# Moving the last normalisations and the second routing ahead of the shared layer's gated blocks

## The chip, the cores and the metric

The kernel runs on one core of one Trainium2 chip. The metric is the device time of one execution in microseconds. The kernel before was timed three times: 634.33 us median, 632.7 to 634.37.

## The reference, cut to what matters

The model has three layers. An S4D kernel of length 256 is concatenated with 128 text tokens, which gives `h` of 8 sequences x 384 tokens x 256 features. A retention layer with a feed-forward net follows, then a mixture of experts with a shared expert.

```python
h = jnp.concatenate([ssm(...), txt], axis=1)                  # 8 x 384 x 256
# attention layer, on x = layernorm(h)
sig = sigmoid(x @ W_ret + b_ret); ret = scan(0.5 * s + 0.5 * carry)
h1  = layernorm(x + ret) * ln1_scale + ln1_bias
out = layernorm(h1 + gelu(h1 @ W1 + b1) @ W2 + b2) * ln2_scale + ln2_bias
h = h + out
# mixture of experts, on z = layernorm(h), 3072 tokens, 8 experts, top 2
scores = softmax(z @ gate_w.T); topk_w, topk_idx = top_k(scores, 2)
pos = cumsum(one_hot(topk_idx)) - 1; keep = pos < capacity    # 960 rows per expert
y  = sum over kept experts of topk_w * (silu(z @ we_gate) * (z @ we_up)) @ we_down
sh = (silu(z @ ws_gate.T) * (z @ ws_up.T)) @ ws_down.T
h = h + y + sh
```

## The kernel before, in words

Tokens are worked on in 8 batches of 384 (`SEQ`), numbered 0 to B-1 = 7. Every float32 product is made of three matmuls in the fp32r format: high part x high part, high x low, low x high. An ACT copy makes the high part, a DVE subtraction the low part (`x_low`, `a_low`, `g_low`).

**Order.** Each engine has its own written order; nothing is planned by a tool. The engines meet through semaphores. The attention phase (`attention`) is a software pipeline of 8 steps. Behind it, in the same functions, come hand-written lists in which the last two batches of attention are mixed with the first jobs of the shared layer. These lists then hand over to `route_and_go_on` of the experts phase, of which DVE, ACT and PE each have one.

**What ends attention for a batch t.** DVE takes statistics of the feed-forward rows (`stats_2`, three BATCH_NORM_STATS2) and runs a chain of 16 small instructions, each waiting for the one before (`chain_b`). ACT normalises (`n2_rows`). DVE scales by ln2 (`scaled`, L625), adds into H (`new_h`, L630), takes statistics of H (`stats_z`) and runs the chain again (`chain_a`; once for batches 6 and 7 together). ACT normalises to z (`z_of`), PE turns z to features (`turn_z`, L936), ACT copies it to zT (`z_columns`, L830), PE makes the router's logits (`logits`, L1026), ACT copies them out.

**Routing** is done twice: for batches 0 to 3 in `attention` and for 4 to 7 in `route_and_go_on`. On DVE it is `scores`, `shares` (after an Exp on ACT), `best(0)`, `best(1)`, `weights`, and, after PE has made prefix counts (`places`, L1206 and L1210), `place(0)` and `place(1)` with ten small instructions each (L1186 to L1197). The semaphores `routed` then let POOL start the scatters: 6 indirect DMAs for each batch (L1234), which write token rows from a ring in SBUF to `expert_rows` in HBM. Rows are put into the ring by ACT (`z_staging` for batches 0 to 3, the inner `z_of`, L1580, for 4 to 7). POOL takes the batches in order.

**The shared layer** has jobs 0 to 6 ahead of the experts and job 7 behind. A job has 4 blocks `hidden_s(b, j)` (12 matmuls of 384 columns, L1679 to L1681) and one `down_s(b)` (36 matmuls of 256 columns, L1704 to L1706). Behind each hidden block ACT does `silu`, DVE `gated` (L1443), ACT `a_high`, DVE `a_low`. The PSUM of the blocks has two slots, so a hidden block waits until the `gated` of two blocks earlier is done:

```python
if not first:
    pe.wait_ge(a_ready, blk - 1)
```

Its first block also waits for `x_low` of the job. Behind `down_s(5)`, PE turns the first expert's rows (`turn(0, 0)`, L1732), which waits for the load `xin`; that load is issued by SP (L1367) once all 48 scatters have landed. Then come `down_s(6)` and 16 expert units. ACT stages batches 6 and 7 for the scatter only behind the four blocks of job 4:

```python
if b == IN_DRAIN:
    expert_weights(0, 0)
    z_of(ROUTED_FIRST + 2)
    z_of(ROUTED_FIRST + 3)
```

**Order before, at the place of the change.** On DVE: first routing, residuals, `stats_2(7)`, `chain_b`, then `gated(0, 0)` and so on, with `place(0)` and `place(1)` behind `gated(0, 0)` and `gated(0, 1)`, `scaled`/`new_h`/`stats_z` of batches 6 and 7 between the gated blocks of jobs 0 and 1, `chain_a` behind `gated(1, 1)`. On PE: hidden blocks of job 0, two of job 1, `down(0)`, two more, `turn_z(6)`, `hidden(2, 0)`, `turn_z(7)`, `hidden(2, 1)`, the logits of 6 and 7, then `route_and_go_on`, where `places` stands behind `hidden_s(3, 1)`.

## Time and profile before

| | before |
|---|---|
| median of 3 runs | 634.33 us (632.7 to 634.37) |
| the profiled execution | 634.9 us, of which the span is 633.2 us |
| PE busy | 484.3 us (76%) |
| DVE busy | 431.1 us (68%) |
| ACT busy | 300.4 us (47%) |
| POOL busy | 146.0 us (23%) |
| mean granted TensorE clock | 0.899 |

The span is the time between the first and the last instruction of the profile; the device time of the same execution is 1.7 us longer. Times of the trace are microseconds from the start of the span. PE is the matmul engine, DVE the vector engine, ACT the scalar engine, POOL GpSimd, SP the engine that issues DMAs. A matmul row's duration overlaps with the next one's, so costs on PE are read from start to start. The change acts on 312 to 440 us: attention's last batch ends there, the shared layer's jobs run, and the token rows are scattered for the experts.

### The profile page before, as it was taken

How to read it: one execution, taken by the hardware profiler on the slowest of the kernel's cores; microseconds unless marked ns; L12 is line 12 of the kernel's file. 1: busy time of each engine (PE TensorE's matmuls, PEld its weight loads, DVE VectorE, ACT ScalarE, POOL GpSimd, SP SyncE). 2: the span in 40 equal slices, each digit the busy share in tenths (PEclk: the TensorE clock that was granted, in tenths of full speed). 3: DMA queues.
4: the chain of work that ended last, by engine and by line, in shares of the span. 5: the costliest groups of instructions: out<-in, count | busy, mean ns of one | idle time of the engine just before them, and what ended most of it. 6: DMA issues, size and time to landing. Idle time of an engine off the chain costs nothing.

```text
span 633.2 us, 11864 instructions
## 1 busy us (share of the span) xinstructions
PE 484.3 (76%) x4596; PEld 458.4 (72%) x4596; DVE 431.1 (68%) x1106; ACT 300.4 (47%) x537; POOL 146.0 (23%) x169
## 2 busy tenths in 40 slices
PE   0034551459999999999988898997999999999930
PEld 0023441349999999999987888997998988889830
DVE  4999863665889879779677756643555655556367
ACT  1612112536778768767955555542333443343300
POOL 1000002000000000000002750771035645546600
PEclk9995555668999999999988999999999999999995
DMA  5997225306021033020010320227426444642188
GB/s 137 419 418 265 65 51 162 51 0 175 1 26 26 1 26 26 1 26 1 1 50 20 106 89 2 80 107 161 110 82 172 93 124 124 162 115 56 47 321 278
DMA packets 39194, 66.13 MB, mean 104 GB/s; under 512 B 13940, under 2 KB 30968, under 8 KB 38888
## 3 DMA queue, kind: packets, MB, share of 16 engines
q1 hardware_dynamic: 29496, 49.29, 25.1%
q0 software_dynamic: 8576, 16.01, 11.0%
q8 instruction: 33, 0.54, 0.4%
q10 hardware_dynamic: 1072, 0.15, 0.1%
q14 instruction: 17, 0.14, 0.1%
HBM read 32.69 MB, written 34.44 MB: 106 GB/s over the span
## 4 chain that ended last, share of the span: by engine, by line
PE 40%; DVE 13%; DMA 10%; issue 8%; POOL 8%; ACT 5%; POOLq 0%; DVEq 0%; SPq 0%; ACTq 0%
DMA xin<-expert_rows 7%; PE blocks L947 7%; PE blocks L949 6%; PE blocks L948 6%; POOL expert_out L1413 4%; POOL expert_rows L1234 3%; DVE H L1488 2%; PE blocks L1679 2%; PE blocks L1681 2%; PE blocks L1680 2%; PE rows L942 2%; PE turn L936 2%; PE turn L1732 2%; PE turn L947 1%; DMA ring<-expert_out 1%
## 5 line engine op out<-in xcount | busy, mean ns | idle before, releaser
L1413 POOL DMA_INDIRECT expert_out<-y_out,out_row x64 | 73.5, 1148 | 82.5 <-ACT y_out L1609 65.5
L1234 POOL DMA_INDIRECT expert_rows<-ring,slot_in x48 | 51.8, 1079 | 107.5 <-DVEq L731 73.3
L372 PE MATMUL psK<-pw_re,l 64*32 64x64 f32 x896 | 26.4, 307 | 64.1 <-DVE pw_im L319 38.5
L372 PEld LDWEIGHTS psK<-pw_re,l 64*32 64x32 f32 x896 | 18.1, 139 | 66.6 <-issue 66.6
L1587 ACT ACTIVATE silu_g<-blocks 128x384 f32<-128x384 f32 (+1 forms) x64 | 33.9, 530 | 64.5 <-PE blocks L1681 64.4
L1679 PE MATMUL blocks<-job_x_hi,sh_w 128*128 128x384 f32 x128 | 45.5, 356 | 7.4 <-DVE job_x_lo L1459 5.2
L1679 PE MATMUL blocks<-job_x_hi,ex_w 128*128 128x480 f32 x128 | 49.9, 390 | 0.0
L947 PE MATMUL blocks<-h_hi,w 128*128 128x384 f32 x128 | 45.1, 352 | 5.1 <-DVE w L591 4.6
L1681 PE MATMUL blocks<-job_x_hi,ex_w 128*128 128x480 f32 x128 | 48.9, 382 | 0.0
L1680 PE MATMUL blocks<-job_x_lo,ex_w 128*128 128x480 f32 x128 | 48.7, 380 | 0.0
L549 POOL DMA_DIRECT2D H<-in_ln_bias x8 | 10.5, 1313 | 158.1 <-ACT xn L772 158.1
L1443 DVE TENSOR_TENSOR act_a<-silu_g,blocks 128x384 f32<-128x384 f32 x32 | 17.7, 553 | 42.7 <-ACT silu_g L1587 42.6
L947 PE MATMUL blocks<-g_hi,w 128*128 128x384 f32 x128 | 45.1, 353 | 0.0
L800 ACT ACTIVATE g<-blocks,b 128x384 f32<-128x384 f32 x64 | 37.6, 587 | 14.6 <-PE blocks L949 14.6
L1680 PE MATMUL blocks<-job_x_lo,sh_w 128*128 128x384 f32 x128 | 44.4, 347 | 0.0
L1681 PE MATMUL blocks<-job_x_hi,sh_w 128*128 128x384 f32 x128 | 44.2, 345 | 0.0
L948 PE MATMUL blocks<-h_lo,w 128*128 128x384 f32 x128 | 44.0, 344 | 0.0
L949 PE MATMUL blocks<-h_hi,w 128*128 128x384 f32 x128 | 43.9, 343 | 0.0
L1598 ACT ACTIVATE job_x_hi<-turn 128x960 fp32r<-128x960 f32 x16 | 15.6, 974 | 57.9 <-PE turn L1732 57.9
L949 PE MATMUL blocks<-g_hi,w 128*128 128x384 f32 x128 | 43.0, 336 | 0.0
L948 PE MATMUL blocks<-g_lo,w 128*128 128x384 f32 x128 | 42.8, 335 | 0.0
L1465 DVE TENSOR_TENSOR job_x_lo<-turn,job_x_hi 128x960 fp32r<-128x960 f32 x16 | 18.5, 1157 | 33.1 <-ACT job_x_hi L1598 33.1
(234 smaller groups left out, 1515.9 us busy)
## 6 DMA issues: line engine op xcount, KB each, us to landing
expert_rows<-H SPq DMA_DIRECT2D x10, 816.0 KB, 19.2
xin<-expert_rows SPq DMA_DIRECT2D x8, 1020.0 KB, 7.8
raw<-in_ex_w SPq DMA_DIRECT2D x8, 768.0 KB, 9.5
expert_out<-H SPq DMA_DIRECT2D x7, 816.0 KB, 22.7
H<-in_ln_bias POOLq DMA_DIRECT2D x8, 384.0 KB, 7.4
out<-H SPq DMA_DIRECT2D x8, 384.0 KB, 6.7
raw<-in_raw_w SPq DMA_DIRECT2D x1, 2304.0 KB, 10.4
raw<-expert_out SPq DMA_DIRECT2D x3, 768.0 KB, 10.1
```

What stands on the lines that cost most here:

```text
L372: mm = pe.matmul(psK[32 * j:32 * j + 32, half, k % 4, g * NB:(g + 1) * NB], l4[o][r, slot, col].rearrange("p c a -> p (c a)"), (pw_re, pw_ ...
L800: A.activation(out, psF[:, f % 2, 0:SEQ], ACT.Gelu_apprx_tanh, bias=b1[:, f:f + 1]).then_inc(gelu, 1)
L947: T.matmul(out, w[0][cols_], act_hi, start=first, stop=False)
L948: T.matmul(out, w[0][cols_], act_lo, start=False, stop=False)
L949: return T.matmul(out, w[1][cols_], act_hi, start=False, stop=last)
L1234: G.indirect_dma_start(out=xs[:, :], out_offset=bass.IndirectOffsetOnAxis(ap=slot_in[:, k, b * TB + t:b * TB + t + 1], axis=0), in_=z_stag ...
L1413: G.indirect_dma_start(out=eo[:, :], out_offset=bass.IndirectOffsetOnAxis(ap=out_row[:, e, h * XT + t:h * XT + t + 1], axis=0), in_=y_out[ ...
L1465: V.tensor_tensor(x_lo[q][:], psX[:, :, 0:HALF], x_hi[q][:].bitcast(F32), ALU.subtract).then_inc(xlo_ready, 1)
L1587: A.activation(silu_g[par][:, 0:w], psGU[:, 2 * par, 0:w], ACT.Silu).then_inc(silu_ready, 1)
L1679: T.matmul(out, w[0][at], hi, start=first, stop=False)
L1680: T.matmul(out, w[0][at], lo, start=False, stop=False)
L1681: return T.matmul(out, w[1][at], hi, start=False, stop=last)
```

## The change

It reorders instructions, and changes three waits on PE. Nothing is computed otherwise.

- DVE: `scaled(6)` and `new_h(6)` go into the first routing; `place(0)`, `stats_z(6)` and `place(1)` ahead of `gated(0, 0)`; `scaled(7)`, `new_h(7)`, `stats_z(7)` and `chain_a` come behind `gated(0, 0)` to `gated(0, 2)`. The blocks from `gated(1, 3)` on go into `route_and_go_on`, where the second routing stands some four gated blocks earlier.
- ACT: `z_of` of batches 6 and 7 ahead of `silu(1, 0)`, `z_columns` ahead of `silu(1, 2)`, `z_staging(2)` and `(3)` later, the ring rows of batches 4 and 5 earlier.
- PE: both `turn_z` behind `hidden(1, 1)`, the logits behind `hidden(1, 2)`, `down(0)` behind them, `places` behind `hidden(2, 1)`. `turn_z(7)` uses the other PSUM tensor (`psY`) and waits for `n2_ready` in place of `z_copied`, `lg_kept` and `routed`; `logits(7)` no longer waits for the copy of `logits(6)`.

```diff
--- before.py
+++ after.py
@@ -710,8 +710,10 @@
             dve.wait_ge(masks_made, NE + 3)
             shares()
             g_low(B - 1, 3)
+            scaled(B - 2)
             best(0)
             g_low(B - 1, 4, 5)
+            new_h(B - 2)
             best(1)
             g_low(B - 1, 6)
             weights()
@@ -721,42 +723,33 @@
             residual(B - 1, 0)
             jobs.shared_low(1)
             residual(B - 1, 1)
+            place(0)
             stats_2(B - 1)
             chain_b(B + 1, LOW)
+            stats_z(B - 2, LOW)
+            place(1)
+            dve.sem_inc(routed, 1)
             jobs.gated(0, 0)
-            place(0)
+            jobs.x_low(1)
+            scaled(B - 1)
             jobs.gated(0, 1)
             jobs.a_low(0, 0)
-            place(1)
-            dve.sem_inc(routed, 1)
-            jobs.x_low(1)
+            new_h(B - 1)
             jobs.gated(0, 2)
             jobs.a_low(0, 1)
-            scaled(B - 2)
-            new_h(B - 2)
+            stats_z(B - 1, HIGH)
+            chain_a(B, slice(LOW.start, HIGH.stop))
             jobs.gated(0, 3)
             jobs.a_low(0, 2)
-            stats_z(B - 2, LOW)
-            scaled(B - 1)
             jobs.gated(1, 0)
             jobs.a_low(0, 3)
-            new_h(B - 1)
-            stats_z(B - 1, HIGH)
+            keep_z(B - 2, B, LOW)
+            keep_z(B - 1, B, HIGH)
             jobs.gated(1, 1)
             jobs.a_low(1, 0)
-            chain_a(B, slice(LOW.start, HIGH.stop))
-            keep_z(B - 2, B, LOW)
-            keep_z(B - 1, B, HIGH)
+            jobs.x_low(2)
             jobs.gated(1, 2)
             jobs.a_low(1, 1)
-            jobs.x_low(2)
-            jobs.gated(1, 3)
-            jobs.a_low(1, 2)
-            jobs.add(0)
-            jobs.gated(2, 0)
-            jobs.a_low(1, 3)
-            jobs.gated(2, 1)
-            jobs.a_low(2, 0)
             dve.wait_ge(lg_kept, B)
             jobs.route_and_go_on()
 
@@ -904,27 +897,21 @@
             jobs.a_high(0, 0)
             jobs.silu(0, 2)
             jobs.a_high(0, 1)
-            z_staging(2)
             jobs.silu(0, 3)
             jobs.a_high(0, 2)
+            z_of(B - 2, B, LOW)
+            z_of(B - 1, B, HIGH)
             jobs.silu(1, 0)
             jobs.a_high(0, 3)
-            z_staging(3)
+            z_staging(2)
             jobs.silu(1, 1)
             jobs.a_high(1, 0)
+            z_columns(B - 2, X)
+            z_columns(B - 1, Y)
             jobs.x_high(2)
-            z_of(B - 2, B, LOW)
-            z_of(B - 1, B, HIGH)
             jobs.silu(1, 2)
             jobs.a_high(1, 1)
-            z_columns(B - 2, X)
-            jobs.silu(1, 3)
-            jobs.a_high(1, 2)
-            z_columns(B - 1, X)
-            jobs.silu(2, 0)
-            jobs.a_high(1, 3)
-            jobs.silu(2, 1)
-            jobs.a_high(2, 0)
+            z_staging(3)
             logits(B - 2, psX[:, 0, :])
             logits(B - 1, psX[:, 1, :])
             jobs.route_and_go_on()
@@ -1010,16 +997,17 @@
                 pe.wait_ge(z_ready, t + 1)
                 if t + 2 < B:
                     pe.wait_ge(r_ready, t + 3)
-                else:
-                    pe.wait_ge(z_copied, t)
+                elif t == B - 2:
                     pe.wait_ge(lg_kept, B - 2)
                     pe.wait_ge(routed, 1)
+                else:
+                    pe.wait_ge(n2_ready, B)
                 to_features(zn_of(t), ps).then_inc(z_turned, 1)
 
             def logits(b, bank):
                 pe.wait_ge(z_copied, b + 1)
                 pe.wait_ge(r2_ready, min(DC * (b + 3), DC * B))
-                if b:
+                if 0 < b < B - 1:
                     pe.wait_ge(lg_kept, b)
                 for j in range(TB):
                     for k in range(DC):
@@ -1102,14 +1090,9 @@
                 jobs.hidden(0, j)
             jobs.hidden(1, 0)
             jobs.hidden(1, 1)
-            pe.wait_ge(n2_ready, B)
-            jobs.down(0)
+            turn_z(B - 2, psX)
+            turn_z(B - 1, psY)
             jobs.hidden(1, 2)
-            jobs.hidden(1, 3)
-            turn_z(B - 2, psX)
-            jobs.hidden(2, 0)
-            turn_z(B - 1, psX)
-            jobs.hidden(2, 1)
             pe.wait_ge(z_copied, B)
             logits(B - 2, psX[:, 0, :])
             logits(B - 1, psX[:, 1, :])
@@ -1499,29 +1482,36 @@
 
             def route_and_go_on():
                 scores()
+                shares()
+                best(0)
+                gated_s(1, 3)
+                a_low_s(1, 2)
+                best(1)
+                gated_s(2, 0)
+                a_low_s(1, 3)
+                weights()
+                add(0)
+                gated_s(2, 1)
+                a_low_s(2, 0)
+                x_low_s(3)
+                place(0)
                 gated_s(2, 2)
                 a_low_s(2, 1)
-                shares()
+                place(1)
+                dve.sem_inc(routed, 1)
                 gated_s(2, 3)
                 a_low_s(2, 2)
-                best(0)
+                gated_s(3, 0)
                 a_low_s(2, 3)
-                x_low_s(3)
-                gated_s(3, 0)
-                best(1)
+                add(1)
                 gated_s(3, 1)
                 a_low_s(3, 0)
-                weights()
-                add(1)
                 gated_s(3, 2)
                 a_low_s(3, 1)
-                place(0)
                 gated_s(3, 3)
                 a_low_s(3, 2)
-                place(1)
-                dve.sem_inc(routed, 1)
+                x_low_s(IN_DRAIN)
                 a_low_s(3, 3)
-                x_low_s(IN_DRAIN)
                 add(IN_DRAIN - 2)
                 for b in range(IN_DRAIN, SH_FIRST):
                     blocks(b, lambda j: x_low_s(b + 1) if j == 1 and b + 1 < SH_FIRST else None)
@@ -1625,24 +1615,30 @@
             def route_and_go_on():
                 act.wait_ge(route, 2)
                 A.activation(rt["sc"][:, ROUTED_FIRST * TB:, :], rt["lg"][:, ROUTED_FIRST * TB:, :], ACT.Exp).then_inc(r_exp, 1)
+                silu_s(1, 3)
+                a_high_s(1, 2)
+                silu_s(2, 0)
+                a_high_s(1, 3)
+                silu_s(2, 1)
+                a_high_s(2, 0)
+                x_high_s(3)
+                silu_s(2, 2)
                 a_high_s(2, 1)
-                silu_s(2, 2)
-                a_high_s(2, 2)
-                silu_s(2, 3)
-                a_high_s(2, 3)
-                x_high_s(3)
-                silu_s(3, 0)
-                a_high_s(3, 0)
-                silu_s(3, 1)
-                a_high_s(3, 1)
                 act.wait_ge(counted, 1)
                 z_of(ROUTED_FIRST)
+                silu_s(2, 3)
+                a_high_s(2, 2)
+                silu_s(3, 0)
+                a_high_s(2, 3)
+                silu_s(3, 1)
+                a_high_s(3, 0)
                 silu_s(3, 2)
+                a_high_s(3, 1)
+                z_of(ROUTED_FIRST + 1)
+                silu_s(3, 3)
                 a_high_s(3, 2)
-                silu_s(3, 3)
+                x_high_s(IN_DRAIN)
                 a_high_s(3, 3)
-                x_high_s(IN_DRAIN)
-                z_of(ROUTED_FIRST + 1)
                 for b in range(IN_DRAIN, SH_FIRST):
                     if b + 1 < SH_FIRST:
                         x_high_s(b + 1)
@@ -1752,16 +1748,18 @@
                     down_e(i, r - 1)
 
             def route_and_go_on(lg_kept):
+                down_s(0)
+                hidden_s(1, 3)
+                hidden_s(2, 0)
+                hidden_s(2, 1)
+                pe.wait_ge(counted, 1)
+                pe.wait_ge(lg_kept, B)
+                places(T, psX[:, 1, :], rt, ROUTED_FIRST * TB, NT).then_inc(prefix, 1)
                 hidden_s(2, 2)
                 hidden_s(2, 3)
                 down_s(1)
-                hidden_s(3, 0)
-                hidden_s(3, 1)
-                pe.wait_ge(counted, 1)
-                pe.wait_ge(lg_kept, B)
-                places(T, psX[:, 1, :], rt, ROUTED_FIRST * TB, NT).then_inc(prefix, 1)
-                hidden_s(3, 2)
-                hidden_s(3, 3)
+                for j in range(SB):
+                    hidden_s(3, j)
                 down_s(2)
                 for b in range(IN_DRAIN, SH_FIRST):
                     for j in range(SB):
```

## Rows read from the trace of the kernel before

**Rows 1.** Chain of waits, 427 to 445 us (start, us, what).

```profile
428.93 2.43 DMA expert_rows<-ring,slot_in
...
431.44 7.74 DMA xin<-expert_rows
...
439.22 1.04 PE turn L1732 x8
```

**Rows 2.** Waits of PE, 320 to 450 us (us in total, times, longest).

```profile
PE blocks L1679 <- DVE job_x_lo L1459: 5.2, 3, 2.1
PE turn L1732 <- DMA xin<-expert_rows: 3.7, 1, 3.7
PE rows L942 <- DVE r2T L600: 2.2, 1, 2.2
```

**Rows 3.** Windows of PE: stretch, length, busy (count), granted clock, DMA share, GB/s.

```profile
328.00:334.00 6.00, 5.81 (x24) 0.50 0.38 132
344.70:348.40 3.70, 3.68 (x12) 0.55 0.21 78
440.00:446.00 6.00, 6.00 (x40) 0.72 0.95 226
```

**Rows 4.** Timeline of PE: start, us, line, operation, count, [idle before <-releaser].

```profile
344.72 0.41 PE L1679 MATMUL blocks<-job_x_hi,sh_w 128*128 128x384 f32 x1 [1.86 <-DVE act_a L1443]
...
366.86 1.40 PE L1026 MATMUL turn<-gate_w,zT 128*128 128x8 f32 x12
...
385.38 0.97 PE L1210 MATMUL turn<-cnt,ones 128*128 128x96 bf16 x23
...
397.04 0.44 PE L1679 MATMUL blocks<-job_x_hi,sh_w 128*128 128x384 f32 x1 [2.05 <-DVE job_x_lo L1459]
...
405.57 0.28 PE L1704 MATMUL rows<-sh_w,a_hi 128*128 128x256 f32 x1
...
409.88 0.34 PE L1679 MATMUL blocks<-job_x_hi,sh_w 128*128 128x384 f32 x1
```

**Rows 5.** Timeline of DVE, 319 to 357 us.

```profile
319.08 0.56 DVE L596 TENSOR_TENSOR g_lo<-g,g_hi 128x384 fp32r<-128x384 f32 x1 [1.26 <-ACT g_hi L800]
...
327.53 0.61 DVE L600 SCALAR_TENSOR_TENSOR r2T<-blocks,cols,h1T 128x384 f32<-128x384 f32 x1
329.77 1.09 DVE L558 BATCH_NORM_STATS2 st<-rows 128x6 f32<-128x256 f32 x3 [1.64 <-PE rows L942]
...
337.67 0.25 DVE L1186 TENSOR_TENSOR r_tmp<-oh,turn 128x96 f32<-128x96 f32 x1
...
339.88 0.55 DVE L1443 TENSOR_TENSOR act_a<-silu_g,blocks 128x384 f32<-128x384 f32 x1
...
348.75 0.94 DVE L625 TENSOR_TENSOR h1n<-h1n,ln2s 128x768 f32<-128x768 f32 x1
...
353.44 0.16 DVE L409 TENSOR_TENSOR mv<-st 128x6 f32<-128x6 f32 x1
...
356.45 0.17 DVE L586 COPY rz<-rs 128x3 f32<-128x3 f32 x1
```

**Rows 6.** Timeline of ACT.

```profile
333.80 1.48 ACT L772 ACTIVATE h1n<-rows,nm,rs 128x256 f32<-128x256 f32 x3 [7.28 <-DVE nm L426]
...
336.67 0.49 ACT L1587 ACTIVATE silu_g<-blocks 128x384 f32<-128x384 f32 x1
...
356.45 1.59 ACT L772 ACTIVATE zn<-H,nm,rs 128x256 f32<-128x256 f32 x3 [3.71 <-DVE nm L426]
...
410.26 0.19 ACT L1226 ACTIVATE ring<-who 128x3 f32<-128x3 f32 x1
```

**Rows 7.** Timeline of POOL, the row scatters.

```profile
343.97 1.13 POOL L1234 DMA_INDIRECT expert_rows<-ring,slot_in  x1 [73.34 <-DVEq L731]
...
396.24 1.59 POOL L1234 DMA_INDIRECT expert_rows<-ring,slot_in  x1 [20.14 <-ACT ring L1226]
...
414.31 0.98 POOL L1234 DMA_INDIRECT expert_rows<-ring,slot_in  x1 [0.30 <-issue]
```

## The prediction, made before the changed kernel ran

> **What bounds the kernel now.** I read first the shares of busy time: PE 76%, everything else less. Then the chain of waits, which between 396 and 439 us does not run over PE: it is the row scatters on POOL, the last one issued at 428.93, its landing, then 7.74 us of loading `xin`, and at 439.22 the first turn of expert rows [rows 1]. Then the waits of PE: 3.7 us for that load, 5.2 us in three stalls for `x_low`, 2.2 us for the last residual [rows 2]. Then the granted clock, which tells what an idle stretch costs beyond itself: 0.50 from 328 to 334, 0.55 in the block at 344.7, 0.72 from 440 to 446 [rows 3]. A level of 0.5 is 1.2 GHz, 1.0 is 2.4 GHz, so a stretch of length L at mean clock c loses (1 - c) x L: 3.0, 1.7 and 1.7 us. Each stands behind idleness of PE (2.2, 1.86 and 3.68 us); the idle 2.05 us at 397.04 has none [rows 4]. So between 326 and 446 us PE is the bound only in stretches; the small work of attention's last two batches, the second routing, and the rows' way through HBM hold it up. From 446 us on PE is the bound, but for short waits, and what starts there moves as one piece. So I ask when `turn(0, 0)` begins and at what clock `down(6)` behind it runs.
>
> **Units of the sum.** Start to start, at full clock: a hidden block (405.57 - 397.04) / 4 = 2.13 us, a `down` 409.88 - 405.57 = 4.31, one batch's logits 1.4, `places` 1.0 [rows 4]. On DVE: one `place` 339.88 - 337.67 = 2.21; `chain_a` 356.45 - 353.44 = 3.0; `scaled`, `new_h` and `x_low` 0.9 each, `stats_z` 1.0 (as the 1.09 of `stats_2`, whose end overlaps), gated or low part 0.5 [rows 5]. `stats_2` and `chain_b` together: ACT starts on their result at 333.80, 4.0 us behind 329.77. On ACT: `n2_rows` to `silu(0, 0)` 336.67 - 333.80 = 2.9 (a table load included), a normalisation of a batch 1.5, ring rows 1.5 + 2 x 0.19 = 1.9 with its gap, silu or high part 0.4, `z_columns` 0.75 [rows 5, 6] (the last from no row of its own; the 768-column DVE row takes 0.94, bounds 0.7 to 0.95).
>
> **Part 1: `scaled(6)` and `new_h(6)` inside the first routing.** DVE has 1.26 us idle ahead of 319.08, waiting for ACT [rows 5]. `scaled(6)` (0.9) stands there and costs nothing. `new_h(6)` comes behind it, where DVE never idles until the residuals, so the second residual starts 0.9 us later, 328.4 in place of 327.53 [rows 5]. PE's idle time ahead of the last residual's rows grows from 2.2 to 3.1 us [rows 2]. If ACT's wait gave more cover it would cost 0; without any, 1.8. I take 0.9.
>
> **Part 2: DVE from 328.9 to 347.9.** In order: `place(0)` 2.2 (its prefix is made at about 326) to 331.1; `stats_2` and `chain_b` 4.0 to 335.1; `stats_z(6)` 1.0; `place(1)` 2.2 to 338.3, which is `routed` (before, about 1 us ahead of 343.97, so 343.0) [rows 7]. ACT meanwhile: `n2_rows(7)` at 335.1, silu at 338.0, so `gated(0, 0)` starts at 338.6, just behind `place(1)`: `place(1)` and `stats_z(6)` lie wholly in a time in which DVE stood idle before. Then `x_low(1)`, `scaled(7)`, `gated(0, 1)`, `a_low(0, 0)`, `new_h(7)`, `gated(0, 2)`, `a_low(0, 1)`, `stats_z(7)`: 3 x 0.9 + 5 x 0.5 (the first gated included) + 1.0 = 6.2, and 0.1 of waiting for ACT's `x_high(1)`, to 344.9; `chain_a` 3.0, to 347.9. Before, it ended at 356.45 [rows 5]. That is 8.5 us earlier, the heart of the change. What is queued behind `chain_a` on DVE is `gated(0, 3)`, and PE's `hidden(1, 1)` waits for it: PE, done with `hidden(1, 0)` at 346.0, stalls until 348.4, 2.4 us (against 1.86 + 0.3 before, in the same place of the list), and I expect a loss of 1.7 us of clock there too.
>
> **Part 3: ACT from 347.9 to 356.0.** `z_of(6)`, `z_of(7)` 3.0; `silu(1, 0)`, `a_high(0, 3)` 0.8; `z_staging(2)` 1.9; `silu(1, 1)`, `a_high(1, 0)` 0.8; `z_columns` twice 1.5: 8.0, to 356.0 [rows 6]. PE in that time has `hidden(1, 1)` slowed (2.1 + 1.7), two turns and `hidden(1, 2)`, to 355.8: the slower clock is hidden under ACT, but with only 0.2 us to spare. `keep_z` and the gated blocks of DVE fit in gaps. If the clock stays low longer, its excess adds one to one.
>
> **Part 4: PE from 356.0 to the first block of job 4.** Two logits 2.8; `down(0)`, `down(1)`, `down(2)` 3 x 4.31 = 12.9; nine hidden blocks 19.2; `places` 1.0: 35.9, and 0.1 for the wake-up behind ACT: 392.0. Before, that block starts at 397.04 [rows 4]. What can stall it: `places` waits for `best(1)`. Logits are copied at 359.6 (behind `z_staging(3)`), Exp and its table load are over at 361.4, `shares` and `best(0)` at 364.0, `gated(1, 3)` at 366.6, `best(1)` at 368.7; PE asks at 369.6. `hidden(2, 2)` needs `gated(2, 0)` (369.2, asked at 370.5), `hidden(2, 3)` needs `gated(2, 1)` behind `weights` and `add(0)` (371.9, asked at 372.6). `x_low(3)` is made at 373.3, asked at 379; `x_low(4)` at 391, asked at 392. All are in time, by margins of 0.7 to 6 us; these waits were the three stalls of 5.2 us. So T4, the start of job 4, moves by 5.1 us. Bounds: 0 if each stall comes back in another place; and no more than 5.1 even if PE keeps the full clock in part 3, since ACT sets 356.0.
>
> **Part 5: the rows for the experts.** POOL starts at 339.3 instead of 343.97; its 24 scatters, 1.33 us apart as from 414.31 to 428.93 (11 steps) [rows 1, 7], end at 371.3. Second `routed`: DVE passes `x_low(3)` at 373.3, `place(0)` 375.5, `gated(2, 2)`, `a_low`, `place(1)` 378.7. POOL goes on at about 379.5, against 396.24. But batch 6 is staged only behind job 4's blocks: before at 410.45, 13.4 us behind T4 [rows 6]. Thus the lead of 17 us is not kept: POOL does the 12 scatters of batches 4 and 5 by 397 and waits until T4 + 13.4 + 0.5 (wake-up, an estimate below the 1.33 of a scatter). The last scatter starts 11 x 1.33 = 14.6 later, T4 + 28.5; landing and the issue of the load 2.5, T4 + 31.0; the load with its wake-up 439.22 - 431.44 = 7.8: T4 + 38.8. Before it was T4 + 42.2 because POOL, not ACT, was late (batch 6 began at 414.31, 3.4 us behind its staging). PE reaches the turn at T4 + 38.5 (397.04 to the end of `down(5)`, 439.22 - 3.7 = 435.5). So its wait falls from 3.7 to 0.3 us, and with it goes, I expect, the loss of 1.7 us (0.72 over 6 us [rows 3]) in `down(6)`; bounds 0 and 1.7, I take 1.6. The first scatters overlap the first expert weights' load a few us longer; POOL's slack (371 to 379) covers that.
>
> **Sum.** 5.1 + 3.4 + 1.6 = 10.1 us off the profiled span: 633.2 to 623.1. That execution took 634.9 us and the median is 634.33, 1.1 above the span, so I forecast 624.3 us.
>
> **A rule against it.** Idleness of PE ahead of the last rows grows from 2.2 to 3.1 us, and one of 2.4 us comes ahead of `hidden(1, 1)` [rows 2, 4]; the low clock followed such idleness three times in this trace [rows 3]. The Trainium skill (TensorE: Matmul & The Clock Gate, "What's actually happening") says that the throttled state is the default and that activity releases it. By that rule a stretch of often interrupted PE work may stay at 1.2 GHz as a whole; the trace agrees so far as the low level follows idleness, but the 2.05 us at 397.04 did nothing. It is the mechanism of rival C, whose price comes from rows.
>
> **Rivals.**
>
> A, T4 does not move: the serial work of DVE and ACT from 328 to 356 takes as much as before, or a late gated block puts a stall in the place of each one removed (DVE must do a routing between gated blocks, and margins are 0.7 us). For it: margins in part 4; against: DVE is idle in most of what is filled. Gain only 3.4 + 1.6 = 5.0: 629.3 us.
>
> B, the rows do not gain on PE: POOL or the loads are late again (scatters up to 2.3 us apart, a slower `xin`), the turn stays at T4 + 42.2 and `down(6)` slow. Gain 5.1: 629.2 us.
>
> C, slower: the clock. From 335 to 366 PE has eight blocks (`hidden(0, 1)` to `hidden(2, 0)`), a `down` and two logits. Each block at 1.2 GHz costs 1.7 us more [rows 3]; the `down` and the logits at most double, 5.7 together. Low for the whole: 13.6 + 5.7, less 3.3 of stalls that it would fill and 1.7 already counted = 14.3, against a gain of 10.1: 638.5 us. It decides from six blocks at the low level beyond the one expected. Against: before, behind each of the three idles the clock was back within some 3 to 7 us [rows 3].
>
> D, nothing is gained: A and B together, 634.3 us. For it speaks that most of the change lies beside PE's work; against it, that both chains lead to the one turn at 439.22.
>
> **How the numbers follow.** Forecast 0.62, its own range 622 to 626.5 (0.5 us on each term of parts 1 to 3, 1 us on the landing); A 0.16; B 0.12; C 0.05; D 0.05. The range 621.0 to 630.0 takes in A and B. A measurement tells 0.3%, 1.9 us, from nothing: forecast, A and B lie beyond it; D lies within: faster 0.90, same 0.05, slower 0.05.
>
> **What would show it.** In the changed kernel's profile: `chain_a` ends near 348 and the two copies to zT near 356; one stall of about 2.4 us ahead of `hidden(1, 1)`, none from 356 to 392; job 4 starts at 392; POOL waits some 8 us for ACT's ring rows between batches 5 and 6; PE's wait for `xin` is under 1 us and the clock 1.0 through `down(6)`. Wrong would make it: a stall ahead of `places` or `hidden(2, 3)`, POOL without that wait, or a wait for `xin` over 2 us.

## The result, and the profile after

The changed kernel takes 625.61 us in the median of 4 runs (624.37 to 626.97), the kernel before 634.03 of 4 runs beside it. The ratio is 0.9872 [0.9845, 0.9898], 8.4 us less. The forecast was 624.3, in a range of 621.0 to 630.0. The profiled execution took 626.97 us, with a span of 625.2 against 633.2.

**How the two traces are compared.** The profiled execution of after was already 1.58 us late when the change begins: attention's last run of 36 matmuls starts on PE at 320.69, before it was 319.11. Nothing that the change touches lies ahead of it, and the places where it starts range from 317.2 to 320.7 in the profiles below. So I count from that start, and call the start of job 4 counted in this way T4': 397.04 - 319.11 = 77.93 before.

The waits of PE from 320 to 450 us, after (us in total, times, longest); they answer to [rows 2]:

```profile
PE rows L929 <- DVE r2T L600: 3.1, 1, 3.1
PE blocks L1675 <- DVE act_a L1426: 2.2, 1, 2.2
PE turn L1728 <- DMA xin<-expert_rows: 0.6, 1, 0.6
```

The three stalls for `x_low` (5.2 us) are gone, and 3.7 us for `xin` became 0.6. What stayed are the two that the prediction named. The timeline of PE, after (start, us, line, operation, count, idle time and releaser), as [rows 4]:

```profile
330.64 1.54 PE L929 MATMUL rows<-ident,r2T 128*128 128x128 f32 x6 [3.07 <-DVE r2T L600]
...
349.94 0.55 PE L1675 MATMUL blocks<-job_x_hi,sh_w 128*128 128x384 f32 x1 [2.25 <-DVE act_a L1426]
...
357.20 2.85 PE L1014 MATMUL turn<-gate_w,zT 128*128 128x8 f32 x24
...
359.90 0.37 PE L1700 MATMUL rows<-sh_w,a_hi 128*128 128x256 f32 x1
...
365.79 0.34 PE L1675 MATMUL blocks<-job_x_hi,sh_w 128*128 128x384 f32 x1
...
372.11 0.22 PE L1189 MATMUL turn<-cnt,below 128*128 128x96 bf16 x1
...
381.62 0.34 PE L1675 MATMUL blocks<-job_x_hi,sh_w 128*128 128x384 f32 x1
...
394.37 0.34 PE L1675 MATMUL blocks<-job_x_hi,sh_w 128*128 128x384 f32 x1
...
433.31 1.04 PE L1728 MATMUL turn<-ident,xin 120*128 120x120 f32 x8 [0.55 <-DMA xin<-expert_rows]
...
438.50 0.68 PE L1728 MATMUL turn<-ident,xin 120*128 120x120 f32 x5
```

From 349.94 to 432.76 PE never waits. Job 4 starts at 394.37, T4' = 73.68, 4.25 us earlier than before. `down(0)` goes from 359.90 to 365.79: 5.89 us, where 4.31 were counted. Windows of PE in the same kernel (stretch, length, busy, granted clock, DMA share, GB/s) show why:

```profile
350.00:354.00 4.00, 4.00 (x15) 0.57 0.34 114
360.00:364.00 4.00, 4.00 (x23) 0.57 0.30 108
366.00:372.00 6.00, 6.00 (x36) 1.00 0.26 98
434.00:440.00 6.00, 6.00 (x52) 1.00 0.97 229
```

The low clock at 350 stands behind the stall of 2.25 us, as forecast. The one at 360 stands behind no idle time at all: PE is busy in all of 4.00 us, and in all of the time from 349.94. The last line is `down(6)`, at full clock, where [rows 3] had 0.72.

DVE and ACT, after, as [rows 5, 6]. First DVE: the second residual, the end of `place(1)`.

```profile
329.98 0.61 DVE L600 SCALAR_TENSOR_TENSOR r2T<-blocks,cols,h1T 128x384 f32<-128x384 f32 x1
...
339.62 0.17 DVE L1180 TENSOR_TENSOR slot_in<-pos,keep 128x12 uint32<-128x12 f32 x1
```

Then ACT: `z_of` behind `chain_a`, the second copy to zT, Exp between its table loads.

```profile
349.46 1.58 ACT L765 ACTIVATE zn<-H,nm,rs 128x256 f32<-128x256 f32 x3 [2.93 <-DVE nm L426]
...
356.35 0.80 ACT L823 ACTIVATE zT<-rows 128x768 f32<-128x768 f32 x1
...
360.22 0.26 ACT L827 ACTIVATE lg<-turn 128x24 f32<-128x24 f32 x2
360.50 1.28 ACT L1617 ACT_TABLE_LOAD   x1
361.79 0.28 ACT L1617 ACTIVATE sc<-lg 128x96 f32<-128x96 f32 x1
362.10 1.28 ACT L1577 ACT_TABLE_LOAD   x1
```

Less 1.58 us each, the residual is at 328.40 (forecast 328.4), the end of `chain_a` at 347.9 (347.9), and the copies are done at 355.6 (356.0). The scatters on POOL, after, as [rows 7] (the first of all, of batch 4 and of batch 6), with the end of the chain of waits, as [rows 1], behind them:

```profile
340.76 1.12 POOL L1217 DMA_INDIRECT expert_rows<-ring,slot_in  x1 [68.56 <-DVEq L731]
...
381.81 1.25 POOL L1217 DMA_INDIRECT expert_rows<-ring,slot_in  x1 [9.14 <-DVEq L1501]
...
408.46 0.98 POOL L1217 DMA_INDIRECT expert_rows<-ring,slot_in  x1 [9.24 <-ACT ring L1209]
```

```profile
422.98 2.42 DMA expert_rows<-ring,slot_in
...
425.48 7.79 DMA xin<-expert_rows
```

POOL starts its second group at 381.81 in place of 396.24 and gives the lead back at 408.46, where it waits 9.24 us for ACT's ring rows of batch 6. From there the rows need 24.85 us to the turn, T4 + 38.94.

**The balance** of the two spans, in us:

| | change | forecast |
|---|---|---|
| offset ahead of the change | +1.58 | |
| T4' | -4.25 | -5.1 |
| from T4 to `turn(0, 0)` (42.18 to 38.94) | -3.24 | -3.4 |
| `down(6)` and its turns (to the second turn, 6.70 to 5.19) | -1.51 | -1.6 |
| smaller waits later | -0.58 | |
| span | -8.0 | -10.1 |

**Where T4' comes from** is not where the prediction put its stress. I split it at the end of `down(1)`, up to which both orders have the same work on PE once `places` (0.88 us) is taken out of after. These are the last row of `down(1)` and the two waits behind it, before:

```profile
378.45 0.28 PE L1706 MATMUL rows<-sh_w,a_hi 128*128 128x256 f32 x1
380.16 0.44 PE L1679 MATMUL blocks<-job_x_hi,sh_w 128*128 128x384 f32 x1 [1.43 <-DVE job_x_lo L1459]
...
385.33 0.22 PE L1206 MATMUL turn<-cnt,below 128*128 128x96 bf16 x1 [0.69 <-DVE cnt L1174]
```

The end of `down(1)`, counted from 319.11, lies at 378.73 - 319.11 = 59.62 before. After it lies at 381.78 - 320.69 - 0.88 = 60.21: 0.59 us *later*, with the 1.6 us that `down(0)` lost to the clock in it. The gain, 4.84 us, comes behind it: 397.04 - 378.73 = 18.31 before, 12.59 + 0.88 = 13.47 after. Before, three waits stand there, of 1.43 us (`x_low(3)`), 0.69 (`places` for `best(1)`) and 2.05 (`x_low(4)`), 4.17 in all, and each restart costs some 0.2 more. (The 5.2 us in three stalls of the prediction are 1.43, 2.05 and 1.69 for `x_low(2)`, which lies ahead of `down(1)`.) So attention's list and the second routing had to be taken apart on the chip.

### The profile page after: what moved, and what is told of

Read it like the earlier page. It is cut to its first block, busy times and chain, and to the rows that moved or that the text cites. A ratio compares the mean times of both kernels' runs of the same rounds, so it can differ in the third digit from the quotient of the medians.

```text
span 625.2 us, 11862 instructions
## 1 busy us (share of the span) xinstructions
PE 484.3 (77%) x4596; PEld 459.7 (74%) x4596; DVE 431.2 (69%) x1106; ACT 299.2 (48%) x537; POOL 143.7 (23%) x169
## 4 chain that ended last, share of the span: by engine, by line
PE 46%; DMA 10%; DVE 9%; issue 7%; POOL 6%; ACT 4%; POOLq 0%; SPq 0%; DVEq 0%; ACTq 0%
DMA xin<-expert_rows 7%; PE blocks L934 7%; PE blocks L936 6%; PE blocks L935 6%; POOL expert_out L1396 5%; PE blocks L1675 4%; PE blocks L1676 3%; PE blocks L1677 3%; DVE H L1471 2%; PE turn L923 2%; PE rows L1700 2%; PE rows L1702 2%; PE rows L1701 2%; PE rows L929 2%; PE turn L1728 2%
## 5 line engine op out<-in xcount | busy, mean ns | idle before, releaser
L1217 POOL DMA_INDIRECT expert_rows<-ring,slot_in x48 | 49.6, 1034 | 102.1 <-DVEq L731 68.6
L596 DVE TENSOR_TENSOR g_lo<-g,g_hi 128x384 fp32r<-128x384 f32 x64 | 34.7, 548 | 8.0 <-ACT g_hi L793 7.5
```

The costliest lines, as they stand in the source:

```text
L596: V.tensor_tensor(g_lo[:, f, :], g[f % NG][:], g_hi[:, f, :].bitcast(F32), ALU.subtract).then_inc(g_split, 1)
L1217: G.indirect_dma_start(out=xs[:, :], out_offset=bass.IndirectOffsetOnAxis(ap=slot_in[:, k, b * TB + t:b * TB + t + 1], axis=0), in_=z_stag ...
```

## The experiments

Each kernel was timed beside the kernel before on the same chip; "ratio" is against it. The diffs are against the changed kernel.

### The changed kernel again

No edit.

> The changed kernel once more, on the chip of the runs beside it. Ratio to the kernel before 0.987 (0.984 to 0.990); between the clocks' ups and downs ahead of 160 us its profile should again show job 4 starting about 86.0 us behind hidden(B-1, 0), at the full clock but for three stretches (first shared blocks, hidden(1, 1), down(0)).

625.17 us, ratio 0.9876 [0.9856, 0.9896]. T4' is 73.70, `turn(0, 0)` waits 0.4 us. But inside, PE took another way. The common start is at 317.23, so 3.46 us earlier than in the first profile. A window over the same work shows 0.72 where the first had 0.50 (328 to 334 here, 331.5 to 337.5 there), both behind 3.1 us of idle time, and 1.00 behind the 2.23 us ahead of `hidden(1, 1)`, where the first had 0.57:

```profile
328.00:334.00 6.00, 6.00 (x32) 0.72 0.31 123
...
346.50:350.50 4.00, 4.00 (x26) 1.00 0.35 120
```

Waits of PE, this run, 326 to 450 us:

```profile
PE blocks L1675 <- DVE act_a L1426: 4.3, 2, 2.2
PE rows L929 <- DVE r2T L600: 3.1, 1, 3.1
PE turn L1014 <- ACT zT L823: 1.3, 1, 1.3
```

Of the three slow stretches that were expected, the one at `hidden(1, 1)` did not come. Against after there are 2.1 us more of waiting for gated blocks and 1.3 for zT. What the full clock gave, PE spent waiting, and T4' is the same to 0.02 us. This bears out part 3: from 328 to 357 DVE and ACT set the time, and the slower clock of PE is hidden under them.

### Attention's list alone

The changed kernel with the old `route_and_go_on` of all three engines behind it; the blocks that the change had moved into it, `gated(1, 3)` to `gated(2, 1)` with their partners on ACT and PE, go back to the end of attention's lists, behind the logits. On DVE the list behind is:

```diff
-                shares()
-                best(0)
-                gated_s(1, 3)
-                a_low_s(1, 2)
-                best(1)
...
-                place(0)
                 gated_s(2, 2)
                 a_low_s(2, 1)
-                place(1)
-                dve.sem_inc(routed, 1)
+                shares()
                 gated_s(2, 3)
                 a_low_s(2, 2)
-                gated_s(3, 0)
+                best(0)
                 a_low_s(2, 3)
-                add(1)
+                x_low_s(3)
+                gated_s(3, 0)
+                best(1)
```

> The attention part of the change alone; the second routing keeps its old places among the gated blocks (places behind hidden(3, 1), place(1) ahead of a_low(3, 3)). Theory (attention's serial DVE and ACT work sets the start of job 4, the early scatters only fill a wait on ACT's ring rows): place(1) ahead of x_low(4) costs PE a stall of 1 to 1.5 us ahead of job 4; POOL gets the second routing's result at about 390 but still finishes batch 5 before the ring rows of batch 6 are there; so 1 to 1.5 us slower than the changed kernel, 626.8 us, and turn(0, 0) still 38.8 to 39.0 behind job 4's start. Rival (the second routing's early place is where the gain is, through POOL's lead of 17 us): most of the gain goes, the time is 631 to 634 us and turn(0, 0) comes 42 us behind job 4's start.

635.65 us, ratio 1.0046 [1.0028, 1.0063]: slower than before, where 626.8 was expected. T4' is 80.20. PE's and DVE's timelines of this kernel, the waits of interest:

```profile
382.06 0.44 PE L1679 MATMUL blocks<-job_x_hi,sh_w 128*128 128x384 f32 x1 [2.25 <-DVE job_x_lo L1459]
399.90 0.44 PE L1679 MATMUL blocks<-job_x_hi,sh_w 128*128 128x384 f32 x1 [2.05 <-DVE job_x_lo L1459]
```

```profile
367.63 0.56 DVE L1443 TENSOR_TENSOR act_a<-silu_g,blocks 128x384 f32<-128x384 f32 x1 [8.82 <-ACT silu_g L1587]
...
376.13 0.56 DVE L1443 TENSOR_TENSOR act_a<-silu_g,blocks 128x384 f32<-128x384 f32 x1 [2.80 <-ACT silu_g L1587]
...
381.06 0.95 DVE L1459 TENSOR_TENSOR job_x_lo<-zT,job_x_hi 128x768 fp32r<-128x768 f32 x1
```

The early end of `chain_a` is there (`hidden(1, 1)` starts at 348.96, the logits at 356.21). But DVE then sits idle for 8.82 us, because the old list has gated blocks next, and these wait for PE's `down(0)`. The routing that could fill the gap comes later, between gated blocks, and holds back `x_low(3)` to 381.06. Two of the old stalls are back, and the clock falls behind them: 0.64 from 382 to 386, 0.72 from 399 to 405. At the end of `down(1)` this kernel stands at 379.81 - 319.70 = 60.11, as after does, and with the same slow `down(0)` (5.89 us). So attention's list alone brings PE to that point no earlier than the kernel before: what it wins there, `down(0)` loses. The turn comes at T4 + 41.35, not at 38.8 to 39.0 as expected: 1.7 us of that is the slow clock in job 4, and PE waits 1.29 us for `xin`.

I had expected one stall, of 1 to 1.5 us ahead of job 4, and two of over 2 us came. What stands ahead of `x_low` on DVE sets them here, although the list begins earlier.

### The second routing alone

The order of before in attention (with its `gated` and `add` up to `a_low(2, 0)`), and behind it a tight order of the routing. It is not the changed kernel's own list, which begins one job earlier (at `gated(1, 3)`), but one drawn together in the same way from `gated(2, 2)` on:

```diff
-            chain_a(B, slice(LOW.start, HIGH.stop))
             jobs.gated(0, 3)
...
+            chain_a(B, slice(LOW.start, HIGH.stop))
...
+            jobs.gated(1, 3)
+            jobs.a_low(1, 2)
+            jobs.add(0)
...
             dve.wait_ge(lg_kept, B)
             jobs.route_and_go_on()
```

> The kernel before, with attention's end as it was; only the second routing is drawn together: best(0) and best(1) around gated(2, 2), x_low(3) ahead of weights, places ahead of hidden(3, 0), place(0) and place(1) behind gated(3, 0) and gated(3, 1), x_low(4) ahead of a_low(3, 3), ring rows of batches 4 and 5 earlier. Theory now (each x_low that waits behind routing work on DVE stalls PE, and with the routing done at about 388 POOL is through batch 5 before batch 6 is staged): the stalls ahead of hidden(3, 0), places and job 4 fall from 4.2 to about 1 us, job 4 starts 3.7 us earlier, turn(0, 0) 38.9 us behind it, down(6) at full clock: 8.5 us faster than before, 625.5 us, as much as the whole change. Rival (the gain is in attention's early end, the chains of DVE): under 3 us faster, 631 us or more. Rival (both halves add up): 629 to 630 us.

627.33 us, ratio 0.9906 [0.9881, 0.9931]. T4' is 75.35, `turn(0, 0)` at T4 + 39.10. Waits of PE, this run:

```profile
PE rows L942 <- DVE r2T L600: 2.2, 1, 2.2
PE blocks L1679 <- DVE act_a L1443: 2.2, 2, 1.9
PE blocks L1679 <- DVE job_x_lo L1459: 2.0, 2, 1.7
PE rows L1704 <- DVE H L1474: 1.4, 1, 1.4
```

At the end of `down(1)` it stands at 59.64, like before. Behind it, 1.42 us (`add(1)` late, ahead of `down(2)`) and 0.35 (`x_low(4)`) are left of the 4.17. POOL waits 3.83 us for batch 6, so the rows' path is already that of after. The gain is 5.9 us against the kernel before beside it (633.21), where 8.5 was expected. T4' fell by 2.6, not 3.7, which the wait for `add(1)` explains; the rest stays open.

Set together: the routing alone brings about three quarters of the gain, attention's list alone less than nothing, and both the whole. They are not terms of a sum: the product of the two ratios, 1.0046 and 0.9906, would be 0.995, and together they measured 0.987. Attention's list puts the logits at 36.5 us behind the common start (47.8 before), and in these runs this lead is worth something only where the routing stands at once behind it: the 1.8 us of late `add(1)` and `x_low(4)` are gone in the changed kernel, while the stretch up to the end of `down(1)` is 0.6 us longer.

### The rows earlier and later

Later: batches 6 and 7 are staged behind the first block of job 5. Earlier: ahead of the blocks of job 4. The diff is that of the earlier rows.

```diff
-                    blocks(b)
                     if b == IN_DRAIN:
-                        expert_weights(0, 0)
                         z_of(ROUTED_FIRST + 2)
                         z_of(ROUTED_FIRST + 3)
+                    blocks(b)
+                    if b == IN_DRAIN:
+                        expert_weights(0, 0)
```

> ACT stages batches 6 and 7 behind the first block of job 5 and not behind job 4, about 5.1 us later. Theory (ACT's ring rows of batch 6 start a rigid chain of 12 scatters, landing and load, and PE stands within 0.6 us of it; idleness of 5 us also brings the low clock back): PE's wait for xin 0.55 + 5.1 = 5.6 us, down(6) some 1.5 us longer, time 625.6 + 6.6 = 632.2 us. Rival (PE's path alone bounds, or the load's length gives way): under 2 us slower, 627 us. Rival for the clock only: the wait grows but down(6) keeps 4.3 us: 630.7 us.

> ACT stages batches 6 and 7 ahead of job 4's blocks, in 4 us in which it idles, so that POOL never waits for them. Theory: POOL goes straight on, the load lands 6 us before PE asks, only the last 0.55 us of PE's wait goes: 625.0 us, a difference of 0.1% that the times alone can hardly show, but the profile must show no wait ahead of turn(0, 0). Rival (rows and PE still share something, such as the DMA queues of xin and the first expert's weights): the wait stays, or later loads come late, no gain or a loss of 1 us. Rival (the rows are still the bound of the whole): a gain of several us, 620 us.

Later: 633.01 us, ratio 0.9987 [0.9976, 0.9999], 7.8 us more than the changed kernel beside it. POOL starts batch 6 at 412.81, behind a wait of 14.28 us; behind T4 that is 5.1 us later than after, and the turn comes 5.6 us later (T4 + 44.50). The turn on PE's timeline:

```profile
438.17 1.04 PE L1731 MATMUL turn<-ident,xin 120*128 120x120 f32 x8 [2.50 <-DMA xin<-expert_rows]
```

The total is as expected (632.2), but it is split otherwise: the wait for `xin` is 2.5 us, not 5.6. The rest is a stall of 1.81 us inside job 5, whose `silu` now stands behind 3.8 us of staging on ACT, and a low clock twice. `down(6)` took 6.04 us, from the start of its first matmul to the end of its last; the lengths of a `down` below are taken in the same way, in which one at full clock takes 4.47 us (4.31 from start to start), and the slow `down(0)` of after 6.05 (5.89).

Earlier: 625.64 us, ratio 0.9871 [0.9852, 0.989], the same as the changed kernel. The load is issued at 418.50, which is 5.9 us earlier than after, counted from the common start, and the turn does not wait:

```profile
433.09 0.98 PE L1729 MATMUL turn<-ident,xin 120*128 120x120 f32 x8
434.39 0.35 PE L1701 MATMUL rows<-sh_w,a_hi 128*128 128x256 f32 x1 [0.32 <-DVE H L1457]
```

PE has nothing to take up the lead with, and waits 0.3 us for `add(5)` in its place. (T4' is 75.23 in this profile, as `down(0)` took 7.15 us; it took 7.20 in that of the later rows.) So in the changed kernel the rows' path is no longer the bound but stands right at it: earlier rows gain nothing, and rows that are 5.1 us later bring the turn 5.6 us later. That is part 5 and the wrong side of rival B.

### The stall ahead of `hidden(1, 1)`

```diff
-            chain_a(B, slice(LOW.start, HIGH.stop))
             jobs.gated(0, 3)
             jobs.a_low(0, 2)
+            chain_a(B, slice(LOW.start, HIGH.stop))
```

> The changed kernel with gated(0, 3) ahead of chain_a. PE's stall of 2.2 us ahead of hidden(1, 1) falls under 0.6 us. Theory (what sets the logits is chain_a and ACT behind it, PE only waits for them): everything behind comes 0.5 us later, PE's wait moves to the logits (2 to 3 us there), 626.1 us. Rival (PE's idle time there costs time, by itself or by the clock): 1 to 2.5 us faster, 623 to 624.5 us.

626.66 us, ratio 0.9898 [0.9878, 0.9919]. The stall of 2.2 us is gone, and two others stand in its place. Waits of PE, this run:

```profile
PE turn L923 <- ACT zn L765: 1.8, 1, 1.8
PE rows L923 <- ACT n L765: 0.6, 1, 0.6
```

T4' is 74.20, and ACT's `z_of`, the logits and job 4 all start 0.5 us later behind the common start than after. PE is not the bound here; `chain_a` is, and the 0.5 us put ahead of it is paid. The mechanism and the size (626.1 expected) are those of part 2. The times alone could not show it, as the interval overlaps with that of the changed kernel.

### One PSUM bank for both turns

`turn_z(7)` goes back to psX, and so it must stand later: behind `hidden(1, 2)` and the first copy to zT.

```diff
-            turn_z(B - 1, psY)
             jobs.hidden(1, 2)
+            turn_z(B - 1, psX)
```

> The changed kernel with turn_z(7) in the PSUM tensor of turn_z(6), behind hidden(1, 2), so that it waits for ACT's copy of batch 6 and its own copy comes later. Theory: ACT's path gets a turn of 0.8 us and its wake-up into it, x_high(2) and the logits come 0.9 to 1.0 us later, and all behind: 626.6 us. Rival (ACT has slack there): no difference, 625.6 us.

629.0 us, ratio 0.9933 [0.9912, 0.9954], 2.4 us dearer than expected; T4' 76.37, 2.7 us later than after. The logits of this kernel:

```profile
358.18 3.54 PE L1013 MATMUL turn<-gate_w,zT 128*128 128x8 f32 x24 [0.90 <-ACT zT L823]
```

They start 1.1 us later, take 0.7 us longer, and `down(0)` takes 6.92 us in place of 6.05. So in this profile a delay of 1.1 us had grown to 2.7 by the clock; how much of that repeats is not shown, since `down(0)` took from 5.77 to 7.20 us in profiles with its order unchanged. The second bank, with the earlier turn that it allows, was not priced in the prediction at all, and without it nearly half of the gain goes (0.0061 of the 0.0128 that the ratios show).

### `new_h(6)` out of the first routing

```diff
-            new_h(B - 2)
             best(1)
...
             chain_b(B + 1, LOW)
+            new_h(B - 2)
             stats_z(B - 2, LOW)
```

> The changed kernel with new_h(6) out of the first routing and behind chain_b, ahead of stats_z(6). The last residual is ready 0.9 us earlier and PE idles 2.2 us instead of 3.1 ahead of its rows. Theory (DVE works without a gap from the residual to chain_a's end, so the 0.9 us is paid wherever it stands): chain_a ends at the same distance, job 4 starts as before, no difference, 625.2 us. Rival (PE's longer idleness costs clock in the first shared blocks): 1 to 2 us faster.

624.73 us, ratio 0.9873 [0.9849, 0.9896]: no difference. PE waits 2.2 us for the last residual, not 3.1, and then 2.93 us ahead of `hidden(0, 2)`. The 0.9 us of part 1 stands in a chain that DVE sets, on either side of the residual; where it stands makes no difference at the end. T4' is 73.34. What `new_h(6)` itself costs there, this run cannot show, as the work is still in the chain.

### The clock of `down(0)`: a hidden block ahead of the logits

`down(0)` stood at a low clock in after and in the repeat, and nothing in the prediction made it do so. Both logits, 24 matmuls of 8 columns, are unbroken ahead of it. Here `hidden(1, 3)` is taken from behind `down(0)` to ahead of the logits.

```diff
             jobs.hidden(1, 2)
+            jobs.hidden(1, 3)
             pe.wait_ge(z_copied, B)
             logits(B - 2, psX[:, 0, :])
...
                 down_s(0)
-                hidden_s(1, 3)
```

> The changed kernel with PE's hidden(1, 3) ahead of the logits, in PE's wait of up to 1.3 us for the copies to zT. The product down(0) behind the logits ran at the low clock in all five profiles with the new order (5.8 to 7.2 us for 4.3). Theory: the block fills the wait, job 4 starts up to 1.3 us earlier, with the routing 0.8 us later and its margins of 0.7 us nearly used; and if PE's idle wait is what precedes the low clock, down(0) takes 4.3 us, another 1.5 us: 623 to 624.5 us. Rival (the low clock follows the 24 small matmuls of 8 columns, whatever stands ahead): down(0) stays at 5.8 us or more, 624.5 us. Rival (routing was on the edge): a stall ahead of places or hidden(2, 3), 626 us.

> The kernel with hidden(1, 3) ahead of the logits once more, to see whether down(0) keeps the full clock in a second execution: 4.5 us in the profile, ratio to before 0.982 to 0.986. If the earlier run was luck, down(0) takes 5.8 us or more and the ratio is that of the changed kernel, 0.987.

623.3 us, ratio 0.9843 [0.9818, 0.9867], and again 623.53, 0.9862 [0.984, 0.9885]. T4' is 70.99 in both profiles, 2.7 us earlier than after, and `down(0)` takes 4.55 us in both. Windows of PE, the first of the two runs:

```profile
357.00:360.00 3.00, 3.00 (x28) 1.00 0.40 139
360.00:364.00 4.00, 4.00 (x35) 1.00 0.31 109
```

So the rival of the expectation, that `down(0)` stays slow behind 24 small matmuls whatever stands ahead, fell here, twice. Of the 2.7 us, 1.5 is the clock of `down(0)` (6.05 to 4.55). The rest, about 1.1, is that the logits begin only 1.0 us later (37.53 behind the common start, 36.51 in after) although a block of 2.1 us went ahead of them; after paid that time to zT or to the low clock.

### The same with the stall ahead of `hidden(1, 1)` taken out, and with the logits apart

The first has, beside the edit above, `gated(0, 3)` ahead of `chain_a`, `silu(1, 0)` ahead of `z_of`, both turns behind `hidden(1, 2)`, and the staging of batches 2 and 3 around the copies of the logits. The second is that with the two logits on either side of `hidden(1, 3)`.

```diff
-            jobs.hidden(1, 2)
-            pe.wait_ge(z_copied, B)
+            pe.wait_ge(z_copied, B - 1)
+            pe.wait_ge(z_turned, B)
             logits(B - 2, psX[:, 0, :])
+            jobs.hidden(1, 3)
             logits(B - 1, psX[:, 1, :])
```

> A version meant to be faster: hidden(1, 3) ahead of the logits; gated(0, 3) ahead of chain_a, silu(1, 0) and a_high(0, 3) ahead of the normalisations to z on ACT, both turns behind hidden(1, 2); z_staging(2) and (3) around the copies of the logits. Theory: PE has no stall from hidden(0, 2) to job 4, the logits start 1.9 us earlier than with hidden(1, 3) moved alone (where PE stalled 2.2 us ahead of hidden(1, 1)), the low clock stays away: 621.5 us, ratio 0.981. Rival (the second routing on DVE now bounds): a stall ahead of places, 623 us or more.

> The version before it in this series (no stall ahead of hidden(1, 1)) ran down(0) at the low clock all the same, 6.0 us. Here hidden(1, 3) stands between the logits of 6 and those of 7, so that PE waits 0.7 us for the copy of batch 6 and the 24 small matmuls are never in one run. Theory (the run of small matmuls of 8 columns ahead is what the low clock answers to): down(0) takes 4.5 us, the logits end 0.8 us later, job 4 starts 0.7 us earlier, 621.3 us. Rival (it is the sum of idleness and small work over a longer stretch, whatever its order): down(0) stays at 5.8 us or more, job 4 0.8 us later, 622.8 us.

The first: 622.02 us, ratio 0.9838 [0.9817, 0.9858], the lowest median of all, 3.2 us under the repeat of the changed kernel (though on another chip; by the ratios 0.4%). The stretch is not free of stalls, as had been meant: the 2.2 us ahead of `hidden(1, 1)` are gone, but 1.29 us stand ahead of `hidden(1, 2)`. The logits start at 36.07, 1.5 us earlier than in the kernel with only the block moved, but T4' is 71.01, no earlier, as `down(0)` takes 6.04 us again. So the expectation (no low clock, 0.981) failed. The second: 622.74 us, 0.9838 [0.9814, 0.9862], T4' 70.69, `down(0)` 4.56 us. Its profile is that of its theory, its time (621.3 expected) that of its rival (622.8): of the 1.5 us that `down(0)` gains, T4' shows 0.3, and the ratio nothing. Windows of PE around `down(0)`, the first kernel, then the second:

```profile
355.00:358.00 3.00, 3.00 (x28) 1.00 0.15 46
358.00:362.00 4.00, 4.00 (x24) 0.59 0.21 74
```

```profile
355.00:359.00 4.00, 4.00 (x31) 1.00 0.20 63
359.00:363.00 4.00, 4.00 (x35) 1.00 0.30 109
```

The three kernels with `hidden(1, 3)` moved cannot be told apart by their times. All beat the kernel before. Their four ratios also lie under both of the changed kernel's, by 0.1 to 0.4%, but the intervals overlap.

**What is settled of the clock and what is not.** With `down(0)` directly behind two unbroken logits it was slow in 9 of 11 profiles: after, its repeat, the attention list alone, the rows later and earlier, the gated block first, the one bank, `new_h` late, and the one with the stall ahead of `hidden(1, 1)` taken out (5.77 to 7.20 us). It ran at 4.55 us in the two with only `hidden(1, 3)` moved, and at 4.56 with the logits apart. In the second routing alone, where the logits have 0.37 us between them and hidden blocks on both sides, as in before, no row behind them is slow. So it looks as if the logits in one piece have a part in it; the last pair, in which only their place differs, points to this most directly. It is not shown: there is one profile of each, PE waits 0.4 us between turns and logits in one of them alone, two of eleven profiles with the logits in one piece ran at full clock, and one kernel's clock can differ between two executions at the same place (0.57 and 1.00 behind the stall ahead of `hidden(1, 1)`). A full-clock block directly ahead of the logits is not enough, as the first of that pair shows. What decides stays open.

## Why the prediction was right, and where its steps were off

The time came out 1.3 us over the forecast, and each of the three terms of the sum (T4, the rows' path, `down(6)`) went the way and near the size that was named. T4' came within 0.9 us by two misses that partly cancel (part 4).

**Part 1** stands in its number (second residual 328.4, PE's idle time 3.07), and moving `new_h(6)` behind `chain_b` changed nothing at the end.

**Part 2 and part 3** stand within 0.4 us: `routed` at 338.2 (338.3), `chain_a` 347.9, a stall of 2.25 us and a low clock behind it, the copies at 355.6. The repeat shows that the 1.7 us of clock is not certain (there it stayed at 1.00) and that it makes no difference, as part 3 argued. What failed is the sentence that calls the end of `chain_a` 8.5 us earlier the heart of the change. That end does enter the sum, as the start of PE's unbroken work at 356.0, and a delay put ahead of it is paid (0.5 us in the kernel with `gated(0, 3)` first). But T4 moved by the waits behind `down(1)`, the kernel with the early `chain_a` alone was slower than before (635.65), and the routing drawn together alone brought 5.9 us. What is queued on DVE behind the logits carried most of it.

**Part 4** was mis-sized. It counts `down(0)` at 4.31 us; it took 5.89. This is the term that is missing: T4' fell by 4.25, not 5.1 (+1.6 for `down(0)`, -0.7 since the copies were 0.4 earlier and the blocks a little quicker than counted). That a low clock stands behind idleness was read from [rows 3], where it held three times, and was used as if it held the other way round too, that without idleness there is none. None of the narrow margins failed: `places`, `hidden(2, 2)`, `hidden(2, 3)`, `x_low(3)` and `x_low(4)` were in time.

**Part 5** stands: POOL's wait ahead of batch 6 was 9.24 us (some 8 forecast), the turn came at T4 + 38.94 (38.8), its wait was 0.55 us (0.3), `down(6)` ran at 1.00. One detail was not foreseen, a wait of 1.8 us ahead of batch 5, which costs nothing as POOL had that much and more to give.

**The rivals.** A did not come: the nearest to it is the kernel with the old list behind the logits, where T4' was 2.3 us later than before and 629.3 too kind (635.65 measured). B did not come; with the rows 5.1 us later the price was 7.8 us, where its kind of sum (the delay, and 1.6 for `down(6)`) gives 6.7. C did not come in its size, but its kind did. (Its 5.7 us for the `down` and the logits holds one batch's logits; with two, as its condition says, it is 7.1.) The Trainium skill (TensorE: Matmul & The Clock Gate, "What's actually happening") was cited for a low level as the default that activity releases. The traces agree in that the clock was back at 1.00 each time once work had gone on for a while behind an idle stretch; but at 360 us it was low with PE busy in all of 4.00 us, so that a busy share of 1 in the profile did not go with 2.4 GHz there.

## What to carry to other kernels

A chain that ends earlier is worth what the next item on the same queue can do with it: ask of each list what it waits for at the moment of the gain, and move the consumer in the same edit, for one half alone may give nothing or be slower, as attention's list did here. Where three stalls have the same kind of releaser (here a small DVE operation for the next job), look at what is queued ahead of that operation before looking at the chain that leads there. And when a clock is priced, price the dense stretches too, and look at the granted clock behind each run of very narrow matmuls. A block of wide ones between two such runs is worth a try; here it went with the full clock in one profile, and no gain in time is shown for it.

## What the runs showed of the hardware that I had not expected

- The granted clock fell in a stretch in which PE had no idle row: 0.57 over 360 to 364 us behind 24 matmuls of 8 columns, and up to 7.20 us, first start to last end, for a `down` that takes 4.47 at 2.4 GHz.
- The same idle time does not always lower it. Behind 2.25 us ahead of `hidden(1, 1)` it was 0.57 in the changed kernel's first profile, behind 2.23 us in the second it was 1.00.
- A table load on ACT took 1.28 us, and Exp started 0.01 us behind its end (360.50, 361.79). The Trainium skill (ScalarE: Activation LUTs, "What ACT_TABLE_LOAD costs") has the same load at 1283 ns, and about 1380 ns of draining with it; here no drain is to be seen, as the load starts 0.02 us behind the end of the copy ahead of it. The measured 1.28 us is what these kernels pay.
